# A DeepFM kernel: own load for the first tiles' direct indices, smaller POOL tables, one wait per list of fetches, later memsets

## The diff under test

A transfer of its own, ahead of the large one, brings the direct indices of the first two tiles (`idx_first`), and the first `make_direct` reads them there. POOL no longer writes `ident` and `later` with its own memsets (VectorE does); its iota of 352 elements for `barrier_16` becomes two short ones, whose sum VectorE forms; the two tables of 96 elements become tables of 4, which are broadcast. Of POOL's waits before every fetch only one for each list stays. The memsets of `w1_win` and `w1_direct` move from VectorE's start to behind `make_direct`, and with them the signal on which SP starts the weight loads. The diff, cut:

```diff
         ident = sb("ident", [P, P])
         direct_base = sb("direct_base", [P, DIRECT])
         key_base = sb("key_base", [P, CELLS])
+        half_16 = sb("half_16", [P, NH])
+        field_16 = sb("field_16", [P, S * HT])
         barrier_16 = sb("barrier_16", [P, NH, S, HT], U32)
         barrier_i = sb("barrier_i", [P, NH, S, HT], U32)
         barrier = sb("barrier", [P, NH, S, HT])
         sample_table = sb("sample_table", [P, SPAN])
-        group_low = sb("group_low", [P, NS])
-        group_32 = sb("group_32", [P, NS])
+        group_low = sb("group_low", [P, NG])
+        group_32 = sb("group_32", [P, NG])
         own_no = sb("own_no", [P, 1], U32)
         later = sb("later", [P, P], BF16)
         ones_b = sb("ones_b", [P, P], BF16)
...
         fm_scale = sb("fm_scale", [P, 2])
         fm_shift = sb("fm_shift", [P, 2])
 
+        idx_first = sb("idx_first", [P, HT, DIRECT], I32)
         idx = sb("idx", [P, TILES, F], I32)
         direct_wrap = sb("direct_wrap", [P, TILES, DIRECT])
         direct_value = sb("direct_value", [P, TILES, DIRECT])
...
             first = h // 4 * SPAN + t % HT * P
             return sums_banks[h % 4][rows, first:first + n * P]
 
+        first_loaded = sem("first_loaded")
         idx_loaded = sem("idx_loaded")
         last_loaded = sem("last_loaded")
         w1_loaded = sem("w1_loaded")
...
 
         @block.sync
         def _(sp):
+            sp.dma_start(idx_first[:], r_idx.rearrange("(p t) f -> p t f", p=P)[:, 0:HT, S:F]).then_inc(first_loaded, 16)
             sp.dma_start(idx[:], r_idx.rearrange("(p t) f -> p t f", p=P)).then_inc(idx_loaded, 16)
             sp.dma_start(w1_rows[:], W1[0:S * E, :].rearrange("(f e) n -> f e n", e=E)).then_inc(last_loaded, 16)
             sp.wait_ge(zeros_made, 1)
...
                            allow_small_or_imprecise_dtypes=True).then_inc(base_made, 1)
             nc.gpsimd.iota(key_base[:], [[KEY, CELLS]], base=1, channel_multiplier=0,
                            allow_small_or_imprecise_dtypes=True).then_inc(base_made, 1)
-            nc.gpsimd.memset(ident[:], 0.0).then_inc(ident_made, 1)
-            nc.gpsimd.memset(later[:], 1.0).then_inc(later_made, 1)
+            nc.gpsimd.iota(half_16[:], [[PACE, NH]], base=15, channel_multiplier=0,
+                           allow_small_or_imprecise_dtypes=True).then_inc(tables_made, 1)
+            nc.gpsimd.iota(field_16[:], [[4, S], [0, HT]], base=0, channel_multiplier=0,
+                           allow_small_or_imprecise_dtypes=True).then_inc(tables_made, 1)
+            nc.gpsimd.iota(own_no[:], [[0, 1]], base=0, channel_multiplier=1).then_inc(tables_made, 1)
+            nc.gpsimd.iota(group_low[:], [[-PACE // 2, NG]], base=-1 - 4 * FIRST, channel_multiplier=0,
+                           allow_small_or_imprecise_dtypes=True).then_inc(tables_made, 1)
+            nc.gpsimd.iota(group_32[:], [[2 << FIELD_BITS, NG]], base=0, channel_multiplier=0,
+                           allow_small_or_imprecise_dtypes=True).then_inc(tables_made, 1)
+            nc.gpsimd.iota(sample_table[:], [[1, SPAN]], base=0, channel_multiplier=0,
+                           allow_small_or_imprecise_dtypes=True).then_inc(tables_made, 1)
             gp.wait_ge(later_made, 1)
             nc.gpsimd.affine_select(out=later[:], in_=later[:], compare_op=ALU.is_gt, fill=0.0, base=0,
                                     pattern=[[-1, P]], channel_multiplier=1).then_inc(later_made, 1)
             gp.wait_ge(ident_made, 1)
             nc.gpsimd.affine_select(out=ident[:], in_=ident[:], compare_op=ALU.not_equal, fill=1.0, base=0,
                                     pattern=[[-1, P]], channel_multiplier=1).then_inc(ident_made, 1)
-            nc.gpsimd.iota(barrier_16[:], [[PACE, NH], [4, S], [0, HT]], base=15, channel_multiplier=0,
-                           allow_small_or_imprecise_dtypes=True).then_inc(tables_made, 1)
-            nc.gpsimd.iota(sample_table[:], [[1, SPAN]], base=0, channel_multiplier=0,
-                           allow_small_or_imprecise_dtypes=True).then_inc(tables_made, 1)
-            nc.gpsimd.iota(own_no[:], [[0, 1]], base=0, channel_multiplier=1).then_inc(tables_made, 1)
-            nc.gpsimd.iota(group_low[:].rearrange("p (g s) -> p g s", g=NG), [[-PACE // 2, NG], [0, SLOTS]],
-                           base=-1 - 4 * FIRST, channel_multiplier=0, allow_small_or_imprecise_dtypes=True
-                           ).then_inc(tables_made, 1)
-            nc.gpsimd.iota(group_32[:].rearrange("p (g s) -> p g s", g=NG), [[2 << FIELD_BITS, NG], [0, SLOTS]], base=0,
-                           channel_multiplier=0, allow_small_or_imprecise_dtypes=True).then_inc(tables_made, 1)
 
             def fetch(rows, numbers, semaphore):
                 nc.gpsimd.indirect_dma_start(out=rows, out_offset=None, in_=rows_dram,
...
 
             for kind, n, i in FETCHES:
                 if kind == "direct":
-                    gp.wait_ge(direct_made, 1 if n < HT else 2)
+                    if i == 0 and n in (0, HT):
+                        gp.wait_ge(direct_made, 1 if n < HT else 2)
                     fetch(direct[:, n, i, :], direct_row[:, n, i:i + 1], direct_landed[n])
                 else:
-                    gp.wait_ge(pool_made, min(n // GSTEP, NG - 1) + 1)
+                    if n % GSTEP == 0 and n // GSTEP < NG:
+                        gp.wait_ge(pool_made, n // GSTEP + 1)
                     fetch(pool[:, SLOT_OF[n], LAND], pool_row[:, n:n + 1], pool_landed[n])
 
             gp.wait_ge(left_known, 1)
...
             def left_settle():
                 dve.wait_ge(left_stepped, left_steps[0])
 
-            def make_direct(ts):
-                step(nc.vector.tensor_scalar(direct_wrap[:, ts], idx[:, ts, S:F], 0.0, float(V), ALU.is_lt, ALU.mult))
-                settle()
-                step(nc.vector.scalar_tensor_tensor(out=direct_value[:, ts], in0=idx[:, ts, S:F], scalar=float(V - 1),
+            def make_direct(ts, numbers):
+                step(nc.vector.tensor_scalar(direct_wrap[:, ts], numbers, 0.0, float(V), ALU.is_lt, ALU.mult))
+                settle()
+                step(nc.vector.scalar_tensor_tensor(out=direct_value[:, ts], in0=numbers, scalar=float(V - 1),
                                                     in1=direct_wrap[:, ts], op0=ALU.min, op1=ALU.add))
                 settle()
                 n = ts.stop - ts.start
...
 
             def by_cell(t):
                 return t[:].rearrange("p (g d) f q -> p g (d f q)", d=2)
+
+            def by_group(t):
+                return t[:].rearrange("p (g s) -> p g s", g=NG)
 
             def over_groups(table):
                 return table.unsqueeze(1).broadcast_to([P, NG, CELLS])
...
                         settle()
                         here = there
 
-            nc.vector.memset(w1_win[:], 0.0)
-            step(nc.vector.memset(w1_direct[:], 0.0))
-            settle()
-            nc.vector.memset(direct_wide[:, :, AT.stop:DIR.start], 0.0).then_inc(zeros_made, 1)
+            nc.vector.memset(later[:], 1.0).then_inc(later_made, 1)
+            nc.vector.memset(ident[:], 0.0).then_inc(ident_made, 1)
+            nc.vector.memset(direct_wide[:, :, AT.stop:DIR.start], 0.0)
             nc.vector.memset(ones_b[:], 1.0)
             nc.vector.memset(ones[:], 1.0)
             nc.vector.memset(out_weights[D2:D2 + TERMS, :], 1.0).then_inc(ones_made, 1)
 
-            dve.wait_ge(base_made, 2)
+            dve.wait_ge(base_made, 1)
+            dve.wait_ge(first_loaded, 16)
+            make_direct(slice(0, HT), idx_first[:])
             dve.wait_ge(idx_loaded, 16)
-            make_direct(slice(0, HT))
-            make_direct(slice(HT, TILES))
+            make_direct(slice(HT, TILES), idx[:, HT:TILES, S:F])
+            step(nc.vector.memset(w1_direct[:], 0.0))
+            settle()
+            nc.vector.memset(w1_win[:], 0.0).then_inc(zeros_made, 1)
             step(nc.vector.memset(left_wide[:], 0.0))
 
             step(nc.vector.tensor_scalar(capped[:], idx[:, :, 0:S].rearrange("p (h q) f -> p h f q", q=HT),
...
             settle()
             nc.vector.tensor_tensor(pooled[:], own[:], few.unsqueeze(2).broadcast_to([P, NG, CELLS]), ALU.mult
                                     ).then_inc(pooled_made, 1)
+            dve.wait_ge(base_made, 2)
             step(nc.vector.tensor_tensor(temp, by_cell(value), over_groups(key_base[:]), ALU.add))
             settle()
             dve.wait_ge(pooled_made, 1)
...
             settle()
             take_tops(keys, top_key)
 
-            dve.wait_ge(tables_made, 5)
+            dve.wait_ge(tables_made, 6)
+            step(nc.vector.tensor_tensor(barrier_16[:].rearrange("p h f q -> p h (f q)"),
+                                         half_16[:].unsqueeze(2).broadcast_to([P, NH, S * HT]),
+                                         field_16[:].unsqueeze(1).broadcast_to([P, NH, S * HT]), ALU.add))
+            settle()
```

(9 more changed lines are left out.)

## The program it belongs to

```python
B, F, V, E = (2048, 26, 12500, 16)
linear_term = fm_bias + lin_w[f_ix, idx].sum(axis=1)
e = fm_emb[f_ix, idx]
s = e.sum(axis=1)
fm_out = linear_term + 0.5 * ((s * s).sum(axis=-1) - (e * e).sum(axis=(1, 2)))
d = dnn_emb[f_ix, idx].reshape(B, F * E)
h = relu(d @ W1 + b1)
h = relu(h @ W2 + b2)
dnn_out = (h @ W3 + b3)[:, 0]
comb = jnp.stack([fm_out, dnn_out], axis=1)
return sigmoid((comb @ Wf + bf)[:, 0])
```

## Where the time went without the edit

| what | before |
|---|---|
| median time (3 runs) | 151.97 us (151.93 to 152.01) |
| the profiled execution's own time | 152.08 us |
| its span | 150.3 us |
| POOL busy | 106.7 us (71%), 124 instructions |
| DVE busy | 114.0 us (76%) |
| PE busy | 80.2 us (53%) |
| chain that ended last | POOL 43%, DVE 32%, issue 16% |
| direct fetches, mean of one | 954 ns x64, and 19.9 us idle before them |
| column fetches, mean of one | 945 ns x45, and 13.7 us idle before them |
| b1c load (0.2 KB), issue to landing | 2.2 us |
| POOL's tables end (start 3.68, 0.21 long) | 3.89 us |
| row numbers of the first list of columns end (start 38.37, 0.17 long) | 38.54 us |
| first column fetch starts | 45.27 us |
| last fetch starts | 140.16 us |

### Profiler output for the unedited kernel

One profiled execution on the slowest core, in us unless ns is written; L12 is line 12 of the kernel. 1 busy time (PEld: TensorE's weight loads), 2 busy tenths in 40 slices (PEclk: granted clock), 3 DMA queues, 4 the chain that ended last, 5 costly groups with the idle time before them and its releaser, 6 DMA issues.

```text
span 150.3 us, 1756 instructions
## 1 busy us (share of the span) xinstructions
PE 80.2 (53%) x444; PEld 56.9 (38%) x444; DVE 114.0 (76%) x414; ACT 32.6 (22%) x73; POOL 106.7 (71%) x124
## 2 busy tenths in 40 slices
PE   0010000020330300079999999998999399998451
PEld 0000000020220200068776667756676176775121
DVE  4899999999999992997478969895987298651230
ACT  3000000000000000021334443353435232343321
POOL 7677777777777777777777777777777777777400
PEclk9999999999999999999999999999999968999855
DMA  3242111111111111111111111111111111111100
GB/s 83 26 88 35 16 14 14 16 14 14 14 14 14 14 14 18 14 18 14 14 14 14 16 18 14 14 16 14 14 14 18 14 16 14 18 14 14 14 4 2
DMA packets 6671, 2.75 MB, mean 18 GB/s; under 512 B 4764, under 2 KB 6636, under 8 KB 6658
## 3 DMA queue, kind: packets, MB, share of 16 engines
q0 software_dynamic: 3488, 1.85, 12.3%
q1 hardware_dynamic: 2338, 0.75, 2.1%
q10 hardware_dynamic: 832, 0.01, 0.3%
HBM read 2.59 MB, written 0.01 MB: 17 GB/s over the span
## 4 chain that ended last, share of the span: by engine, by line
POOL 43%; DVE 32%; issue 16%; DMA 3%; PE 2%; POOLq 1%; ACT 1%; DVEq 0%
POOL pool L361 23%; POOL direct L361 19%; DVE to_slot L561 9%; DVE moved L565 3%; DVE rests L442 3%; DMA idx<-in_r_idx 2%; DMA direct<-in_rows,direct_row 2%; DVE top_place L438 1%; DVE top_key L438 1%; DVE sums L559 1%; POOLq L123 1%; DVE left_wide L459 1%; DVE got_field_i L585 1%; DVE so_far L490 1%; PE xt L815 1%
## 5 line engine op out<-in xcount | busy, mean ns | idle before, releaser
L361 POOL DMA_INDIRECT direct<-in_rows,direct_row x64 | 61.1, 954 | 19.9 <-issue 19.2
L361 POOL DMA_INDIRECT pool<-in_rows,pool_row x45 | 42.5, 945 | 13.7 <-issue 13.4
L927 ACT COPY x<-xt 114x512 f32<-114x512 f32 (+2 forms) x36 | 19.0, 527 | 79.1 <-PE xt L815 58.2
L823 PE MATMUL xt<-to_sample,pool 128*114 128x256 f32 x106 | 29.1, 397 | 0.0
L860 PE MATMUL sums<-x,w_win 114*82 114x256 f32 x106 | 27.3, 378 | 0.0
L711 DVE TENSOR_SCALAR to_sample<-tables,sample 128x256 f32<-128x256 f32 x53 | 25.1, 474 | 0.0
L823 PEld LDWEIGHTS xt<-to_sample,pool 128*114 128x114 f32 x106 | 18.1, 181 | 6.4 <-issue 2.9
L860 PEld LDWEIGHTS sums<-x,w_win 114*82 114x82 f32 x106 | 15.8, 151 | 5.8
L815 PE MATMUL xt<-ident,direct_wide 128*114 128x128 f32 x32 | 7.2, 356 | 19.4 <-DVE direct_wide L746 17.6
L709 DVE TENSOR_SCALAR tables<-tables,got_field 128x6 f32<-128x6 f32 x53 | 11.8, 222 | 5.3 <-issue 2.8
L561 DVE TENSOR_TENSOR to_slot<-slot_i,tables 128x3072 bf16<-128x3072 uint32 x4 | 13.4, 3341 | 0.0
(11 more groups left out here) (132 smaller groups left out, 110.7 us busy)
## 6 DMA issues: line engine op xcount, KB each, us to landing
direct<-in_rows,direct_row POOLq DMA_INDIRECT x64, 2.4
pool<-in_rows,pool_row POOLq DMA_INDIRECT x45, 2.4
w_win<-in_W SPq DMA_DIRECT2D x17, 24.0 KB
idx<-in_r_idx SPq DMA_DIRECT2D x1, 208.0 KB, 2.8
w_rows<-in_W SPq DMA_DIRECT2D x1, 88.0 KB
w<-in_W ACTq DMA_DIRECT2D x1, 8.0 KB, 2.8
w<-in_W ACTq DMA_DIRECT2D x1, 0.1 KB, 2.6
b1c<-in_b ACTq DMA_DIRECT2D x1, 0.2 KB, 2.2
```

The lines of the kernel that those rows point to most:

```text
L361: nc.gpsimd.indirect_dma_start(out=rows, out_offset=None, in_=rows_dram, in_offset=bass.IndirectOffsetOnAxis(ap=numbers, axis=0)).then_inc ...
L823: last = nc.tensor.matmul(xt[k % 2][0:X_ROWS, j * SPAN:(j + 1) * SPAN], lhsT=pool[:, v, TURN], rhs=to_sample[:, m % AHEAD, j, :], start=Tr ...
L927: nc.scalar.copy(x[k % 2][0:rows, 0:width], xt[k % 2][0:rows, 0:width]).then_inc(x_kept, 1)
```

## Expected

The prediction took POOL's issue of 109 indirect fetches, one every 1.25 us, to bound the kernel. Its terms summed as 151.97 - 0.5 + 0.2 = about 151.65 us; it predicted 151.6 us, range 151.0 to 152.0.

## On the chip

New time over old: 0.9952, so close to no change.

The changed kernel takes 151.39 us (150.93 to 151.50, 6 runs) where the kernel before took 152.06 us in the same series. The ratio is 0.9952, with an interval of 0.9941 to 0.9962: faster by 0.67 us, a little under half a per cent.

The account below looks back on a forecast made before the run.

Parts of the forecast that it names:

- What bounds the kernel: POOL's issue of 109 indirect fetches, 1.25 us apart: only the first fetch's start and the pitch can move the end.
- The size of the earlier start: At the index load: the first two tiles' indices should come about 0.5 us earlier, a gain of about 0.5 us.
- POOL's tables: Before the first fetch: POOL's shorter tables, done before 3.9 us already, don't hold back the earlier start.
- The memset beside the fetches: At the first two fetches: the 1.22 us memset moved behind the index arithmetic should cost 0.2 to 0.3 us.
- The first fetch's extra time: First fetch beside the left_wide memset: 1.15 us instead of 0.94; with the second, 0.5 us lost in sum.
- The waits: POOL's waits before fetches: its queue runs ahead, the 0.30 us gap is not the wait; leaving them out gives nothing.
- VectorE's slack: VectorE's lists come some 1.8 us later, but the first, ready at 38.54, was first used at 45.27: slack.

## Review

### Why the prediction was right, and which terms of it were wrong

The main cause of the gain is that the first of POOL's 109 fetches starts at 3.54 us instead of 4.61 us, because the first two tiles' indices come by a transfer of their own. Without that transfer the kernel took 152.15 us instead of 151.39 us, no faster than the kernel before at 152.07 us. The fetches follow each other at 1.25 us to the end, except that one early fetch is held up by VectorE, before the change and after it: it ends about 0.81 us behind the instruction with which VectorE caps the indices. The end moved by 0.67 us and not by 1.07 us, because that fetch lost 0.86 us instead of 0.3 us.

The same sum from the held fetch on shows what the earlier start bought: three fetches got through ahead of the held one instead of one. The two are worth 2.50 us. The fetch behind the held one starts 1.94 us later than its counterpart before (9.55 against 7.61 us), since the capping, now behind the moved memsets, ends at 8.44 us instead of 6.49 us. That leaves 0.56 us at this point, and 0.65 us at the last fetch. An earlier start that lets no further fetch through ahead of the held one only lengthens that one.

- **What bounds the kernel.** It was said that only the start of the first fetch and the distance from fetch to fetch can move the end. That held: the last fetch came 0.65 us earlier, the median fell by 0.67 us, and the stretch behind the last fetch's start was 7.59 us in both kernels.
- **The size of the earlier start.** It was put at 0.5 us, from a small load that landed in 2.2 us. This is the term that was mis-sized most: the start came 1.07 us earlier. The own transfer landed 1.76 us after its issue, at 2.57 us, and VectorE started on it at 2.68 us instead of 3.70 us.
- **POOL's tables.** It was said that they don't hold the start back, since they were done before 3.9 us already. With the smaller ones, done at 2.68 us, that is so. But the tables of before would have held it back: with them put back, and the own transfer kept, the first fetch waited until 4.07 us. That is still 0.54 us earlier than before the change, and yet the kernel took 152.44 us beside 152.10 us: only two fetches got through ahead of the held one, which started at 6.77 us and took 2.23 us. So neither the transfer nor the smaller tables gave a gain alone, and the reason is where the held fetch fell, not the start alone.
- **The memset beside the fetches.** A loss of 0.2 to 0.3 us was put down to the moved 1.22 us memset. The loss was there, 1.07 - 0.65 = 0.42 us, but the mechanism was wrong. The memset itself held up no fetch. A fetch beside the moved memset took the usual 0.94 us. The slow fetch is the one that starts while the instruction that caps the indices comes next behind a memset, with no wait between the two: it then ends 0.80 to 0.82 us after the capping, in each of seven kernels. With one wait added, so that the capping is sent only when the memset is over, a fetch that started in the memset took 0.94 us, and the kernel 151.07 us. Before, this cost the second fetch 0.3 us; after, it cost the fourth 0.86 us. The first fetch's extra time was put down to a memset as well; but it took 1.10 us in the changed kernel too, where it ran from 3.54 to 4.64 us and the next memset started at 5.16 us.
- **What the steps are worth together.** The fetches that took longer than 1.25 us from start to start lost about 0.7 us in all before (0.21, 0.29, 0.11, 0.07 us and two of a few hundredths) and about 1.1 us after (0.16, 0.85 and 0.11 us). The difference is the 0.4 us given back.
- **The waits.** It was said that POOL's queue runs ahead, so that the waits left out are worth nothing. With all of them put back the kernel took 151.21 us, and the mean distance of fetches was 1.251 us against 1.250 us.
- **VectorE's slack.** It was said that its later lists don't matter. The first list of columns was ready at 40.74 us (2.2 us later than before) and first used at 44.51 us.

Two errors of opposite sign, the start (0.57 us too small) and what is given back (0.42 us instead of 0.2 to 0.3 us), left the sum at about 151.65 us, within 0.3 us of the measured time. That it came so near is in part luck: the forecast gain of some 0.3 us was about half of the measured 0.67 us, and the account of the early fetches behind it was wrong.

The Trainium skill, page "SBUF — State Buffer", section "SBUF: two separate sides", says that VectorE and GpSimd share a pair of SBUF ports under an exclusive lock, which is held for a whole instruction, and that VectorE takes it for an instruction in a 2-port mode or, against a GpSimd operation that reads SBUF, with two SBUF inputs. The traces agree as far as they go: the capping has one SBUF source and an SBUF result and takes 0.28 us for 352 elements a partition, while the next instruction, with as many elements and a result in PSUM, takes 0.53 us; the instruction that held a fetch up in the run with the added wait has two SBUF inputs; the memsets read nothing. No run here shows the lock itself, and in two points the traces differ from the rule, so that the measurement decides. The held fetch lost 0.86 us although the capping ran for only 0.28 us, so the hold began ahead of the capping's own record. And two SBUF inputs did not always hold a fetch: in the changed kernel eight fetches started during an instruction of 3.35 us that compares two SBUF tables for `to_slot`, over 0.5 us before its end, and took the usual 0.94 us.

What stays open: what in VectorE holds a fetch before the capping's record begins, why the held fetch always needs 0.80 to 0.82 us behind the capping, and how the runs of the changed kernel divide between 150.93 and 151.50 us. That the chance moment at which a fetch starts in the memset sets this spread was argued from the traces and not shown run by run.

### What to carry to other kernels

When one engine issues a long chain at a fixed pitch, look for everything that gates its first link, and move all of it: here the index load and POOL's own tables had each to be out of the way, and either change alone gave no gain. After such a shift, look at the first links again one by one, since they now start beside other instructions of VectorE. Where a POOL fetch that starts beside a long VectorE memset is slow, look at the instruction sent right behind the memset and try a wait between the two. Here this took the hold off the fetch; that it made the kernel faster is not shown (151.07 us instead of 151.39 us, with intervals of the two ratios that overlap). And read the chain's shares with care: taking out POOL's waits took VectorE's share from 32% to 1% and left the time as it was.

### What the runs showed of the hardware that was not expected

An instruction of VectorE appears to hold up POOL before it runs. With the capping sent behind a memset, a fetch that started 0.79 us before that memset's end took 1.80 us, and one that started at the memset's beginning took 2.23 us; with the capping held back by a wait, a fetch beside the same memset took 0.94 us. The 0.80 to 0.82 us by which a held fetch ends behind the capping show in a smaller loss too: the changed kernel's fetch of 66.98 us took 1.06 us and ended 0.82 us behind a VectorE instruction that squares fetched rows (66.93 to 67.22 us).

A 4 KB transfer in 256 pieces of 16 bytes landed in 1.76 us, sooner than the 208 KB transfer behind it (2.9 us) and than ScalarE's loads in the same execution (2.2 us for 8 KB).
